# A four-layer graph network on one core: order of the query/key parts, placing products, values and attention bursts

## The edit

- The query/key part for keys of the first half and features 0 to 127 moves ahead of the second half's transposes; behind those transposes comes the first pair of value rows, which needs the first half alone.
- The 16 placing products are reordered (all four heads of one part together), and each waits for its own part; four of them stand ahead of the last query/key part. The last four go to two other PSUM banks, and the last two of all come behind the scores of units 0 and 1. The scores of units 0 to 3 wait for the copies that they read.
- The other value pairs come one a step instead of two.
- In each step the scores come ahead of the transposes. The context product of a query tile is done in four pieces of 16 products instead of seven of 8 to 12, in every second step. The products that spread the denominators move from step 11 (behind a context piece) to step 12 (without one).
- Buffers of the probabilities are placed in another order, and the store of layer 3's input signals in two halves.

```diff
-    COPIES = 2 * G * HALVES
+    COPIES = [(h, m, half) for half in range(HALVES) for m in range(2) for h in range(G)]
...
-    QK = [(1, 0, 0), (1, 1, 0), (0, 0, 0), (1, 0, 1), (1, 1, 1), (0, 1, 0), (0, 0, 1), (0, 1, 1)]
+    QK = [(1, 0, 0), (1, 1, 0), (0, 0, 0), (0, 1, 0), (1, 0, 1), (1, 1, 1), (0, 0, 1), (0, 1, 1)]
...
-            k = u % P1SLOTS
+            k = (u + P1SLOTS - 2) % P1SLOTS
...
+        def copies_bank(n):
+
+            return ps[0:STACK, ACC + n % 4 if n < 3 * G else TP + n % 2, :]
...
             def stack_copies(b, n):
 
-                h, m, half = n // 4, n // 2 % 2, n % 2
-                if n >= 4:
-                    pe.wait_ge(copies_dve if n % 2 else copies_act, nth(b, COPIES // 2, n // 2 - 1))
+                h, m, half = COPIES[n]
+                pe.wait_ge(pr_free, nth(b, PR_UNITS, pr["qk", (0, m, half)] + 1))
+                if 4 <= n < 3 * G or n >= 3 * G + 2:
+                    copied(b, n - (4 if n < 3 * G else 2))
...
                 if u == 0:
-                    pe.wait_ge(copies_act, nth(b, COPIES // 2, COPIES // 2))
-                    pe.wait_ge(copies_dve, nth(b, COPIES // 2, COPIES // 2))
+                    copied(b, 3 * G - 2)
+                    copied(b, 3 * G - 1)
+                if u < G:
+                    copied(b, 3 * G + u)
...
                 for n, (ft, m, half) in enumerate(QK):
-                    if n == 3:
+                    if n == 4:
                         transpose_x_half(b, 3, 1)
+                        project_pairs(b, "values", W_V, xt_wait(b, 3), range(1))
+                    if n == 7:
+                        for k in range(G):
+                            stack_copies(b, k)
...
-                pe.wait_ge(pr_free, nth(b, PR_UNITS, pr["qk", QK[-1]] + 1))
-                for n in range(COPIES):
+                for n in range(G, 3 * G + 2):
                     stack_copies(b, n)
                 scores(b, 0)
-                PIECES = {7: (0, range(0, 3)), 8: (0, range(3, 6)), 9: (0, range(6, 8)),
-                          10: (1, range(0, 2)), 11: (1, range(2, 4)), 12: (1, range(4, 6)), 13: (1, range(6, 8))}
                 for s in range(UNITS + 10):
-                    if s + 1 < UNITS and s < LAG:
+                    if s + 1 < UNITS:
                         scores(b, s + 1)
-                        project_pairs(b, "values", W_V, xt_wait(b, 3), range(2 * s, 2 * s + 2))
+                    if s == 0:
+                        for n in range(3 * G + 2, 4 * G):
+                            stack_copies(b, n)
+                    if 1 <= s < PAIRS:
+                        project_pairs(b, "values", W_V, xt_wait(b, 3), range(s, s + 1))
                     if LAG <= s < UNITS + LAG:
                         transpose_p(b, s - LAG)
-                    if s + 1 < UNITS and s >= LAG:
-                        scores(b, s + 1)
-                    for at, (g, kts) in PIECES.items():
-                        if s >= at and (s - at) % H == 0 and (s - at) // H < NT:
-                            context(b, 2 * ((s - at) // H) + g, kts)
-                    if s >= 11 and (s - 11) % H == 0 and (s - 11) // H < NT:
-                        spread_denominators(b, (s - 11) // H)
+                    for part in range(2):
+                        grp, late = divmod(s - 7 - 2 * part, G)
+                        if late == 0 and 0 <= grp < 2 * NT:
+                            context(b, grp, part)
+                    if s >= 12 and (s - 12) % H == 0 and (s - 12) // H < NT:
+                        spread_denominators(b, (s - 12) // H)
                     if s >= 16 and (s - 16) % H == 0 and (s - 16) // H < NT:
                         output(b, (s - 16) // H)
```

More of the change, by code:

```diff
@@ L74, in build_program @@
                 [(f"conv {c}", k) for c in range(3) for k in range(PAIRS)] +
-                [("qk", part) for part in QK] + [("values", k) for k in range(PAIRS)])
+                [("qk", part) for part in QK[:4]] + [("values", 0)] + [("qk", part) for part in QK[4:]] +
+                [("values", k) for k in range(1, PAIRS)])
     pr = {unit: n for n, unit in enumerate(PR_ORDER)}
@@ L156, in build_program @@
         with ExitStack() as s:
-            pt_0 = sb("pt_0", [P, P0SLOTS, TPH, P], F32, s)
-            pt_1 = sb("pt_1", [P, P1SLOTS - 2, TPH, P], F32, s)
             c_f = sb("c_f", [P, 2, P], F32, s)
@@ L162, in build_program @@
             rbc = sb("rbc", [P, 2, P], F32, s)
+            pt_1 = sb("pt_1", [P, P1SLOTS - 2, TPH, P], F32, s)
+            pt_0 = sb("pt_0", [P, P0SLOTS, TPH, P], F32, s)
             xr = sb("xr", [P, 2, F], F32, s)
@@ L241, in build_program @@
         ln_done = sem("ln_done")
-        spilled = sem("spilled")
+        spilled = [sem(f"spilled{h}") for h in range(2)]
         qk_hi = sem("qk_hi")
@@ L348, in element @@
                     sp.wait_ge(ln_done, nth(b, LN_PER, 2 * NT + t + 1))
-                    sp.dma_start(x3_d[t], xn[:, t, :]).then_inc(spilled, 16)
+                    sp.dma_start(x3_d[t], xn[:, t, :]).then_inc(spilled[t // TPH], 16)
                 for g in range(G):
@@ L366, in element @@
                     if t == 0:
-                        sp.wait_ge(spilled, nth(b, 16 * NT, 16 * NT))
+                        for half in spilled:
+                            sp.wait_ge(half, nth(b, 16 * TPH, 16 * TPH))
                     if t >= 2:
@@ L610, in row_product, with copied @@
                 last.then_inc(acc_full, 1)
+            def copied(b, n):
+                pe.wait_ge(copies_dve if n % 2 else copies_act, nth(b, 2 * G, n // 2 + 1))
             def stack_copies(b, n):
-                h, m, half = n // 4, n // 2 % 2, n % 2
-                if n >= 4:
-                    pe.wait_ge(copies_dve if n % 2 else copies_act, nth(b, COPIES // 2, n // 2 - 1))
+                h, m, half = COPIES[n]
+                pe.wait_ge(pr_free, nth(b, PR_UNITS, pr["qk", (0, m, half)] + 1))
+                if 4 <= n < 3 * G or n >= 3 * G + 2:
+                    copied(b, n - (4 if n < 3 * G else 2))
                 at = slice(half * 512, (half + 1) * 512)
                 block = lambda k, count: placer[:, (4 * h + k) * HD:(4 * h + k + count) * HD]
-                dst = ps[0:STACK, ACC + n % 4, :]
+                dst = copies_bank(n)
                 if m == 0:
@@ L650, in transpose_p, with context @@
                     last.then_inc(p_full, 1)
-            def context(b, grp, kts):
+            def context(b, grp, part):
                 qt, g = divmod(grp, 2)
[L655 to L663, removed]
+                if part == 0:
+                    pe.wait_ge(p_dve, nth(b, UNITS, G * grp + G))
+                    if grp == 0:
+                        pe.wait_ge(pr_free, nth(b, PR_UNITS, PR_UNITS))
+                    elif g == 0:
+                        pe.wait_ge(c_raw, nth(b, NT, qt))
+                else:
+                    pe.wait_ge(p_act, nth(b, UNITS, G * grp + G))
+                for kt in range(TPH * part, TPH * (part + 1)):
                     for hh in range(G):
@@ L668, in context @@
                                          start=(kt == 0), stop=(kt == NT - 1), tile_position=(0, HD * hh))
[L669 to L672, removed]
+                last.then_inc(ctx_done if part else ctx_half, 1)
             def spread_denominators(b, qt):
@@ L984, in _, with stacks_copied @@
                 normalise(b, 2, NT - 2)
+                def stacks_copied(ns):
+                    for n in ns:
+                        act.wait_ge(copies_full, nth(b, len(COPIES), n + 1))
+                        copy(copies_place(n), copies_bank(n)).then_inc(copies_act, 1)
                 for k, part in enumerate(QK):
@@ L989, in _ @@
                         normalise(b, 2, NT - 1)
-                    if k == 3:
+                    if k == 4:
                         x_transposed(b, 3, 1)
+                    if k == 7:
+                        stacks_copied(range(0, G, 2))
                     ft, m, half = part
@@ L996, in _ @@
                                    bias=cols[:, 2 + m, ft:ft + 1]).then_inc(qk_hi, 1)
-                for n in range(0, COPIES, 2):
-                    act.wait_ge(copies_full, nth(b, COPIES, n + 1))
-                    copy(copies_place(n), ps[0:STACK, ACC + n % 4, :]).then_inc(copies_act, 1)
+                stacks_copied(range(G, 4 * G, 2))
                 for s in range(UNITS + 14):
@@ L1018, in _ @@
                                        accum_out=prow[:, qt % 2, h:h + 1]).then_inc(exp_done, 1)
-                    if s >= 12 and (s - 12) % H == 0 and (s - 12) // H < NT:
-                        qt = (s - 12) // H
+                    if s >= 13 and (s - 13) % H == 0 and (s - 13) // H < NT:
+                        qt = (s - 13) // H
                         act.wait_ge(rbc_full, nth(b, NT, qt + 1))
@@ L1268, in _, with stacks_copied, values @@
                         x_transposed(b, 3, 0)
+                def stacks_copied(ns):
```

(23 more changed lines are left out.)

## What the kernel has to compute

```python
def proj(W, bias):
    y = jnp.einsum('bse,fe->bsf', x, W) + bias
    return y.reshape(b, seq_len, NUM_HEADS, HEAD_DIM).transpose(0, 2, 1, 3)
q, k, v = (proj(Wq, bq), proj(Wk, bk), proj(Wv, bv))
scores = jnp.einsum('bhqd,bhkd->bhqk', q, k) * SCALE
mask = (adj_matrix + bond_matrix)[:, None, :, :]
attn = jax.nn.softmax(scores * mask, axis=-1)
ctx = jnp.einsum('bhqk,bhkd->bhqd', attn, v)
ctx = ctx.transpose(0, 2, 1, 3).reshape(b, seq_len, EMBED_DIM)
return jnp.einsum('bse,fe->bsf', ctx, Wo) + bo
...
x = _layernorm(x + _L3_gnn_ref(x, adj, adj, ...), axis=-1)
```

## The kernel as it stood

| | before |
|---|---|
| median of 3 runs | 3300.64 us (3297.43 to 3300.91) |
| the profiled execution: time, span | 3296.22 us, 3294.1 us |
| mean granted TensorE clock | 0.984 |
| TensorE busy (PE) | 3084.6 us, 94% |
| VectorE busy (DVE) | 2124.2 us, 64% |
| ScalarE busy (ACT) | 1721.0 us, 52% |
| chain that ended last | PE 83%, DVE 11%, ACT 2%, issue 2% |
| mask and maximum of one unit (L1292, DVE) | 1221 ns, x512 |
| copy of half the transposed probabilities (L1311, DVE) | 687 ns, x512 |
| exponential of one unit (L1017, ACT) | 1145 ns, x512 |
| busy in 310 to 350 us (attention of the first element) | PE 39.31, DVE 35.63, ACT 33.42 us of 40 |

### Profiler output for the unedited kernel

One profiled execution on the slowest core, in us unless ns is written; L12 is line 12 of the kernel. 1 busy time (PEld: TensorE's weight loads), 2 busy tenths in 40 slices (PEclk: granted clock), 3 DMA queues, 4 the chain that ended last, 5 costly groups with the idle time before them and its releaser, 6 DMA issues.

```text
span 3294.1 us, 70966 instructions
## 1 busy us (share of the span) xinstructions
PE 3084.6 (94%) x28440; PEld 2662.7 (81%) x28440; DVE 2124.2 (64%) x3844; ACT 1721.0 (52%) x2945; POOL 439.6 (13%) x1666
## 2 busy tenths in 40 slices
PE   7999999999999999999989999899998999989999
PEld 6987789877898778986789867898778987789876
DVE  5626876268762787637866378653787538874387
ACT  3425854258442584426844268432684327743377
POOL 0001210012100121001210012100121001210012
PEclk9999999999999999999999999999999999999999
DMA  5122131121321213202133021330213302133110
GB/s 208 36 68 62 47 138 53 54 65 44 135 70 38 63 50 129 91 22 63 47 129 103 12 67 42 127 103 13 65 50 119 103 19 61 51 116 103 30 33 18
DMA packets 145267, 234.49 MB, mean 71 GB/s; under 512 B 12839, under 2 KB 113964, under 8 KB 144940
## 3 DMA queue, kind: packets, MB, share of 16 engines
q1 hardware_dynamic: 144940, 229.96, 21.7%
HBM read 120.86 MB, written 83.89 MB: 62 GB/s over the span
## 4 chain that ended last, share of the span: by engine, by line
PE 83%; DVE 11%; ACT 2%; issue 2%; POOL 1%; SPq 0%; DVEq 0%; DMA 0%; POOLq 0%; ACTq 0%
PE ps L457 16%; PE ps L459 15%; PE ps L458 15%; PE ps L648 14%; PE ps L666 8%; PE ps L638 7%; DVE rsum L1152 2%; PE ps L537 2%; PE ps L512 1%; DVE xt_lo L1073 1%; PE ps L591 1%; DVE r L1292 1%; DVE pt L1311 1%; DVE al_area L1186 1%; PE ps L526 1%
## 5 line engine op out<-in xcount | busy, mean ns | idle before, releaser
L1292 DVE CUSTOM_DVE_ANT_0 r<-ps,adjn 128x1024 f32<-128x1024 f32 x512 | 625.1, 1221 | 81.5 <-PE ps L638 63.6
L1017 ACT ACTIVATE r<-r,nmax 128x1024 f32<-128x1024 f32 x512 | 586.0, 1145 | 59.0 <-POOL nmax L449 59.0
L457 PE MATMUL ps<-u_hi,t_hi 128*128 128x256 f32 x2048 | 592.5, 289 | 4.8 <-DVE u_lo L1066 4.8
L458 PE MATMUL ps<-u_lo,t_hi 128*128 128x256 f32 x2048 | 583.7, 285 | 0.0
L459 PE MATMUL ps<-u_hi,t_lo 128*128 128x256 f32 x2048 | 583.4, 285 | 0.0
L648 PE MATMUL ps<-ident,r 128*128 128x128 f32 x4096 | 553.4, 278 | 30.7 <-DVE pt L1311 23.7
L648 PEld LDWEIGHTS ps<-ident,r 128*128 128x128 f32 x4096 | 441.4, 141 | 140.0 <-issue 100.9
L822 ACT ACTIVATE pt<-ps 128x512 f32<-128x512 f32 x512 | 304.7, 595 | 190.5 <-PE ps L648 187.3
L457 PEld LDWEIGHTS ps<-u_hi,t_hi 128*128 128x128 f32 x2048 | 396.5, 194 | 8.2 <-DVE u_lo L1066 6.5
L458 PEld LDWEIGHTS ps<-u_lo,t_hi 128*128 128x128 f32 x2048 | 397.1, 194 | 0.0
L459 PEld LDWEIGHTS ps<-u_hi,t_lo 128*128 128x128 f32 x2048 | 396.6, 194 | 0.0
(11 more groups left out here) (157 smaller groups left out, 5391.9 us busy)
## 6 DMA issues: line engine op xcount, KB each, us to landing
adjn<-in_adj SPq DMA_DIRECT2D x64, 512.0 KB, 3.5
t_spill<-t_hi SPq DMA_DIRECT2D x64, 512.0 KB, 4.7
t_spill<-t_lo SPq DMA_DIRECT2D x64, 512.0 KB, 5.6
t_hi<-t_spill SPq DMA_DIRECT2D x32, 1024.0 KB, 5.5
t_lo<-t_spill SPq DMA_DIRECT2D x32, 1024.0 KB, 8.2
xn<-in_x SPq DMA_DIRECT2D x16, 512.0 KB, 5.0
x_spill<-xn SPq DMA_DIRECT2D x64, 128.0 KB, 1.7
q_stack<-u_hi SPq DMA_DIRECT2D x64, 128.0 KB, 2.4
```

Of the source, the lines that this page charges most:

```text
L457: pe.matmul(dst, a_hi, b_hi, start=first, stop=False, skip_group_check=check)
L458: pe.matmul(dst, a_hi, b_lo, start=False, stop=False, skip_group_check=check)
L1017: act.activation(r[:, s % RSLOTS, :], r[:, s % RSLOTS, :], ACT.Exp, bias=nmax[:, s % 4:s % 4 + 1], accum_out=prow[:, qt % 2, h:h + 1]).the ...
L1292: dve.tensor_tensor_reduce(out=r[:, s % RSLOTS, :], in0=ps[:, 2 * (s % 2):2 * (s % 2) + 2, :].rearrange("p a c -> p (a c)"), in1=adjn[:, q ...
```

## Measured

The kernel now needs 1.8% less time.

| | before | after |
|---|---|---|
| median | 3299.03 us (3297.38 to 3300.91, 4 runs) | 3239.95 us (3238.71 to 3242.74, 4 runs) |
| ratio | | 0.9822, 95% interval 0.9805 to 0.9839 |
| profiled execution: time, span | 3296.22, 3294.1 us | 3240.96, 3239.2 us |
| TensorE busy | 3084.6 us, 94% | 3078.7 us, 95% |
| mean granted clock | 0.984 | 0.982 |

What follows compares the result with a forecast made beforehand. TensorE was taken to bound both places of the change. From 3300.6 us, 36 for the entry and 18 for the steady attention were taken off, about 3247 us; likeliest 3250, between 3215 and 3288.

Steps and rivals of the forecast that it cites:

- the entry: Start of the attention, once an element: shorter TensorE waits and less clock loss save 4.5 us an element, 36 us in all.
- the placing products: At the entry: they no longer wait for the last part, two come behind the first scores; 1.5 + 0.6 us an element.
- the steady attention: Query tiles after the entry: fewer entries for context products save 38 us over 64 tiles, half eaten by VectorE; 18 us counted.
- the value pair in the gap: At the entry: the first value pair's 1.4 us fills most of TensorE's first wait and should spare most of the dip.
- The clock at the entry: Clock averages 0.91 over 18 us there, about 1.6 us lost; sparing most of the dip was counted as 1 us an element.
- the count of entries into narrow products: In the steady attention: seven entries a query tile become five, at about 0.3 us each; 0.6 us a tile, 38 us.
- VectorE takes half of it back: In the steady attention: longer pieces delay VectorE's feed, transposes wait for its copy; half the 38 us eaten, 18 us counted.
- The feared slowdown: In the steady attention: TensorE waits for VectorE's copies every second step; 0.8 us more a tile, 51 us, giving 3316 us.
- The cap by the DMA: At the entry: DMA stacks of heads 4 to 7 start no earlier than before and cap the gain; no size given.

## Afterwards

### Why the prediction was right, and where its terms were off

The time came out as forecast, 3240 us in a range of 3215 to 3288, with a likeliest case of 3250. The main cause is at the entry to the attention: with the entry alone changed the kernel took 3266.7 us against 3304.0 before, 37 us less (the kernel before ranged from 3298.6 to 3304.9 there; with the entry added to the other part of the change it was 35 us), and most of that is the placing products, which no longer wait for the last query/key part. The second cause is that the context product enters its narrow products less often: with that part of the change alone the kernel took 3274.6 us, 29 us less. The prediction put the entry at 36 us and the steady attention at 18. That the entry's 4.5 us an element fit so well is in part luck: the placing products gave 3.2 us where 2.1 were counted and the clock 1.4 where 1 was, which made up for the 1.4 of the value pair, of which nothing came up to the first exponential.

- **The main cause at the entry is the placing products.** Each now waits for its own query/key part only, and two of the 16 stand behind the first scores. The prediction gave them 2.1 us an element (1.5 + 0.6). With all 16 put behind the last part again, the kernel took 3268.6 us against 3240.0, and the first exponential came 3.7 us later an element, some half us of it by that kernel's own bank waits. So the placing products are worth 3.2 us up to the first exponential. The term was too small because the placing moved behind the scores was counted only as shorter waits; it fills 0.9 us in which TensorE would wait for the first mask (1.11 us of wait without it). That wait had a price of its own: behind it the clock fell in six of eight entries (0.62 over 4 us in one), 1.5 us each.
- **The step that failed is the value pair in the gap.** The prediction let the pair save 1.4 us an element and, as a consequence, most of a drop of the clock. With the pair put behind the scores again the kernel took 3242.9 us (3239.7 to 3247.7), 3 us more than the changed one and inside the spread of the runs, and the first exponential came no later. Behind the same wait of 1.89 us the clock stayed at its full level in all eight elements. The pair's work costs only 0.7 us an element in its later place, since in the changed kernel the copy behind it waits for the DMA.
- **The clock at the entry** was put at 1 us an element. The dip behind the transposes, 0.57 over 4 us before, is gone in the changed kernel. By an estimate that is worth about 1.4 us: with the placing products put back and the dip gone, the first exponential came 26.9 us behind the first part against 27.8 before, and half a us of that kernel's bank waits has to be added. These 1.4 and the 3.2 us of the placing products make up the 4.6 us of the entry; the pair adds nothing.
- **The clock elsewhere** gave 10 us back, which the prediction did not foresee: the stretch from the last tile to the next element's first query/key part is 1.44 us longer. That the clock falls at all seven element starts (two of seven before) does not explain it alone. With the placing products put back it fell at all seven starts too, and the stretch was 230.57 us as before. Over the traces the stretch goes with two things. One is a second drop, some 67 to 70 us behind the last tile, which was long in six of seven elements after and in three before: where it was long the stretch was 1.2 us longer (231.1 against 229.9 us). The other is the place of the first drop: some 2 us behind the last tile it cost nothing, and 6 to 7 us behind it it went with 0.5 to 1.1 us more. Both are readings across traces, and no run was made for them. The Trainium skill, "TensorE: Matmul & The Clock Gate", section "What's actually happening", puts the clock down to how busy the array was lately. The drops at the entry and at the element starts do stand behind idle time in the traces, but the same wait of 1.9 us stood with a drop and without one, so a single wait did not foretell it.
- **The main cause in the steady attention is the count of entries into narrow products.** The prediction put an entry at 0.3 us, seven of them becoming five. With the seven pieces and the old place of the spreading put back alone the kernel took 3267.0 us; with the old order of scores and transposes put back alone, 3239.4. After the change an entry reads as 0.4 us (0.2 going in, 0.13 coming out, 0.1 on the scores behind, which the prediction left out), two of them 0.8 us a tile, and the tile went from 17.77 to 17.41 us. That and the first tile of each element make 25 us in the trace, and 27 us come back when it is undone, against the 18 forecast. The order of scores and transposes gained nothing of this and costs 0.1 us a tile in the traces.
- **VectorE takes half of it back,** as forecast: two transposes a tile wait some 0.2 us for its copy (the scores ahead hold TensorE 0.68 us instead of 0.47), 0.4 of the 0.8 us. The feared slowdown, a wait in every second step, did not come: in all TensorE waited 7.2 us for these copies, and 19.3 us with the transposes ahead of the scores, which cost nothing in the end since an entry from the scores is 0.04 us cheaper.
- **The cap by the DMA** that fills the stacks of heads 4 to 7 is real but small: in the first element ScalarE stood idle 2.73 us until the stacks had come (296.49), where its copy could have run 1.1 us behind the transposes' start of 294.44, about 1.0 us earlier. With the placing products put back, in the two elements without a drop of the clock, first exponential to first copy took 4.83 us, against 5.60 in the mean of the changed kernel.

What stays open is why the clock falls where it does, and what in the new entry removed the dip. Putting back the pair alone did not bring it back, nor did putting back the placing products alone; both together were not tried, and the fourth query/key part ahead of the transposes was not put back. Nor was the longer wait of TensorE at each element's end tested by itself (1.86 us for the low half of the last context, 1.52 us before; the spreading now comes one step later), nor the pieces without the move of the spreading.

### What to carry to other kernels

Where an engine that works in order switches between wide products and narrow ones packed side by side, count the switches: fewer and longer bursts are worth the cost of a switch each, as long as the engines fed in between have a buffer for the longer gap. Do not count the idle time of the weight loads as time to be won: here it moved by tens of us with the order of the products, and the time did not. A wait that covers all producers is best split by what each consumer reads, and work without an early consumer belongs behind the first step of the next pipeline, whose own waits it fills. Work put into a gap is worth only what it costs in the place that it leaves, so look there first. And count no clock dip as gained before the whole trace has been searched for new ones.

### What the runs showed of the hardware

- A wait of TensorE of 1.88 us was followed by a stretch at a granted clock of 0.57 (274 to 278 us, before), and one of 1.89 us in the same place by none (1.00 over 275 to 279 us, with the value pair put back).
- The drops moved with the schedule: with the steady attention alone changed, the clock still fell at the entry (0.57 in 274 to 278 us) and also at the second element's start (0.61 in 440 to 446 us), where it was 1.00 before.
- What a drop costs depends on where it falls: 1.5 us in the first steps of the attention (6.37 against 4.83 us from first exponential to first copy, placing products put back), and nothing that shows some 2 us behind an element's last tile (229.9 to 230.1 us to the next element's first part, with the drop and without it).
- A switch from full-width transposes to 32-column products left the weight loads idle 0.17 us, and one from the scores 0.37 us; in start-to-start time both cost 0.2 us going in (transposes of 1.00 instead of 0.79 us after; scores of 0.65 us, 353.77 to 354.42, before, against 0.47).
